# Nineteen turns of a software pipeline in place of twenty, with 32 tokens' keys and values made beside the loop

## The diff under test

- The number of layers with three tiles goes from four to five (`THREE = 5`), so there are 4 + 5 x 3 = 19 turns. A core now delivers 247 tokens, the first core the remaining 319.
- Layer 1 then lacks the keys and values of the 32 tokens ahead of its first tile. They are made beside the loop, once: TensorE projects the 32 tokens in four groups of four heads, each on its own 32 partitions (4 x 32 layout), and squares, rotation, root, scaling, transposes and the store of the values follow in small steps (`side_...`). These are placed in the iterations of the turns around turn 4.
- The root of the norms keeps its sum and its first intermediate in PSUM, in spare columns of bank 6, and has nine steps in place of eight; the clamp of the sums is one instruction with a constant. The first output projection therefore also waits for the root of the next turn.
- GpSimd makes the scaled rotary tables of layers 1 to 5 for one tile at a time, three in place of four.
- The order of steps is new on TensorE, VectorE, GpSimd and ScalarE. On ScalarE (not in the diff shown) the last square and the two copies of values move to the end of an iteration, for the turn g + 3; the scaling of the centred rows stands behind their square; the table load for the exponential stands ahead of the weights' rounding, which is done six turns ahead in place of five; and the carry of keys stands right ahead of the copies of queries.

```diff
 REACH = W + 2
-THREE = 4
-OWN = (NT - 1) * P - (THREE - 1) * REACH - W - 1
+THREE = 5
+OWN = (NT - 1) * P - (THREE - 1) * REACH - 1
 FIRST = SEQ - (CORES - 1) * OWN
 ENDS = [FIRST + OWN * c for c in range(CORES)]
...
 SPLIT_STEP = {FIRST_TILE[L] + j: (L, j) for L in range(1, LAYERS) for j in range(PARTS)}
+SIDE_LAYER = LAYERS - THREE
+SIDE = FIRST_TILE[SIDE_LAYER]
+SIDE_CHAIN = SIDE - 1
+SIDE_HEADS = H // NW
+SIDE_COLS = SIDE_HEADS * DH
+SIDE_BANK = 7
 EDGE = N - FIRST
 EDGE_TILE = EDGE // P
...
 SEED_BITS = 0x3FFFFFFF
 SEED_SCALE = 2.0 ** 62.4375
-THIRD_A = 2.0 ** 100, (0.375 * SEED_SCALE ** 5) ** 0.5 / 2.0 ** 100
-THIRD_B = -1.2515 * SEED_SCALE ** 3 / (0.375 * SEED_SCALE ** 5) ** 0.5
-THIRD_C = 1.8765 * SEED_SCALE
 THIRD = 0.375 * SEED_SCALE, -1.2515 * SEED_SCALE, 1.8765 * SEED_SCALE
-RSQRT_OPS = 8
+RSQRT_OPS = 9
...
 QK_BANK = Q_BANK + K_BANK
-GATE_BANK, A_BANK, Y2_BANK, Y_BANK, CEN_BANK, SPREAD_BANK, NORM_BANK = 4, 7, 7, 6, 6, 6, 5
+ROOT_BANK, ROOT_COL = 6, 384
+GATE_BANK, A_BANK, Y2_BANK, Y_BANK, CEN_BANK, SPREAD_BANK = 4, 7, 7, 6, 6, 6
 CEN_COL, BC_COL, Y_COL, Y2_COL = 0, 128, 256, 384
...
+
+            def store_side_v():
+
+                sp.wait_ge(side_copied, 1)
+                for a in range(NW):
+                    dst = v_scr[P:P + W, :].rearrange("t (h g c) -> g t h c", h=2, g=NW)[a]
+                    sp.dma_start(dst, side_v[W * a:W * a + W, :].rearrange("t (h c) -> t h c", h=2)).then_inc(side_stored, 16)
+                sp.wait_ge(side_stored, 16 * NW)
...
-                pool.tensor_tensor(tabl[L % 2][:, r, :], tab[:, r, :], scl[:, L:L + 1, :].broadcast_to([P, 2, 4 * DH]), ALU.mult).then_inc(tabs_ready, 1)
+            def tables(L, first, n):
+
+                if L > 1:
+                    pool.wait_ge(rotated, 4 * (INDEX[(L - 2, first)] + 1))
+                r = slice(first, first + n)
+                pool.tensor_tensor(tabl[L % 2][:, r, :], tab[:, r, :], scl[:, L:L + 1, :].broadcast_to([P, n, 4 * DH]), ALU.mult).then_inc(tabs_ready, 1)
+
+            def side_tables(g):
+
+                if g == SIDE:
+                    pool.wait_ge(in_tabs, 16)
+                    pool.tensor_tensor(tabs[:, :], tabs[:, :], scl[:, SIDE_LAYER, 2 * DH:4 * DH], ALU.mult).then_inc(side_table, 1)
+
+            def side_add(g, x):
+
+                if g == SIDE:
+                    uh = side_u[:, :].rearrange("p (h d) -> p h d", d=DH)
+                    th = side_tr[:, :, :].rearrange("p s (h d) -> p s h d", d=DH)
+                    pool.wait_ge(side_rotated, 1)
+                    lo, hi = slice(32 * x, 32 * x + 32), slice(32 - 32 * x, 64 - 32 * x)
+                    pool.tensor_tensor(uh[:, :, lo], th[:, 0, :, lo], th[:, 1, :, hi], ALU.add).then_inc(side_added, 1)
+
+            def side_scale(g):
+
+                if g == SIDE:
+                    pool.wait_ge(inv_ready, SIDE_CHAIN + 1)
+                    pool.wait_ge(side_added, 2)
+                    x = side_u[:, :].rearrange("p (h d) -> p h d", d=DH)
+                    pool.tensor_tensor(x, x, rn[:, SIDE_CHAIN % 2, 2 * H:].unsqueeze(2).broadcast_to([P, SIDE_HEADS, DH]), ALU.mult).then_inc(side_unit, 1)
             def add_halves(g, j, x):
...
+            def side_square(g):
+                if g == SIDE:
+                    act.wait_ge(side_projected, 1)
+                    act.activation(side_sq[:, :], ps[:, SIDE_BANK, 0:SIDE_COLS], ACT.Square).then_inc(side_squared, 1)
+
+            def side_evac_v(g):
+                if g == SIDE:
+                    act.wait_ge(side_projected, 1)
+                    act.activation(side_v[:, :], ps[:, SIDE_BANK, SIDE_COLS:2 * SIDE_COLS], ACT.Copy).then_inc(side_copied, 1)
+
+            def side_evac_k(g):
+                if g == SIDE:
+                    act.wait_ge(side_trans, 1)
+                    act.wait_ge(scored, 2 * g)
+                    for a in range(2):
+                        r = slice(DH * a, DH * a + DH)
+                        keys = kT[r, a, :, 0:W].rearrange("p (g j) n -> p j g n", j=2)
+                        act.activation(keys, ps[r, SIDE_BANK, 0:2 * P].rearrange("p (j g n) -> p j g n", j=2, n=W), ACT.Copy).then_inc(side_evac, 1)
...
+            def side_project(g):
+
+                if g == SIDE:
+                    pe.wait_ge(in_wqkv[1], 32)
+                    pe.wait_ge(in_wqkv[2], 32)
+                    pe.wait_ge(f_x, 2 * (SIDE - 3))
+                    x = xT[:, 1 + P - W:1 + P]
+                    v3 = wraw[:, 2 * INNER:3 * INNER].rearrange("p (h g c) -> p g h c", h=2, g=NW)
+                    for i in range(NW):
+                        mm = pe.matmul(ps[W * i:W * i + W, SIDE_BANK, 0:SIDE_COLS], x, wraw[:, INNER + SIDE_COLS * i:INNER + SIDE_COLS * i + SIDE_COLS], start=True, stop=True)
+                    for i in range(NW):
+                        mm = pe.matmul(ps[W * i:W * i + W, SIDE_BANK, SIDE_COLS:2 * SIDE_COLS], x, v3[:, i], start=True, stop=True)
+                    mm.then_inc(side_projected, 1)
+
+            def side_transpose(g):
+
+                if g == SIDE:
+                    pe.wait_ge(side_unit, 1)
+                    pe.wait_ge(f_x, 2 * (SIDE - 1))
+                    for j in range(2):
+                        mm = pe.transpose(ps[:, SIDE_BANK, P * j:P * j + P], side_u[:, P * j:P * j + P], ident)
+                    mm.then_inc(side_trans, 1)
+
...
                 pe.wait_ge(k_evac, 4 * g + 2 * b + 2)
+                if g == SIDE:
+                    pe.wait_ge(side_evac, 2)
                 pe.wait_ge(q_evac, 2 * g + b + 1)
...
+                    if g + 1 < G:
+                        pe.wait_ge(inv_ready, g + 2)
                 for k in range(4 * b, 4 * b + 4):
                     mm = pe.matmul(ps[:, Y_BANK, Y_COL:Y_COL + P], wo[L % 2][:, k, :], oT[:, k, :], start=(k == 0), stop=(k == HP - 1))
...
+                    if g == SIDE - 3:
+                        pe.wait_ge(side_copied, 1)
+                        pe.wait_ge(side_squared, 1)
+                        pe.wait_ge(side_rotated, 1)
+                    if g == SIDE - 1:
+                        pe.wait_ge(side_evac, 2)
                 elif b == 1:
                     if g + 1 < G:
...
                 pe.transpose(ps[:, j, 0:P], xend[:, j, :], ident).then_inc(back_trans, 1)
             pe.wait_ge(masks_ready, 3)
-            pe.wait_ge(cleared, 7)
-            for g in range(-3, G):
-                if live(g + 2):
-                    project(g + 2, 1)
-                if live(g + 1):
-                    transpose_q(g + 1, 0)
-                    transpose_q(g + 1, 1)
+            pe.wait_ge(cleared, 6)
+            for g in range(-4, G):
                 if live(g + 2):
                     project(g + 2, 2)
+                if live(g):
+                    project_o(g, 0)
                 if live(g + 1):
                     transpose_k(g + 1, 0)
+                if live(g):
+                    project_o(g, 1)
+                if live(g + 2):
+                    project(g + 2, 3)
+                if live(g + 1):
                     transpose_k(g + 1, 1)
                 if live(g):
-                    project_o(g, 1)
+                    ffn_centre(g)
                 if live(g + 1):
                     scores(g + 1, 0)
-                if live(g):
-                    ffn_centre(g)
-                if live(g + 1):
                     scores(g + 1, 1)
                 if live(g):
                     ffn_variance(g)
                 if live(g + 2):
-                    project(g + 2, 3)
                     project(g + 2, 4)
+                    project(g + 2, 5)
                 if live(g):
                     ffn_spread(g)
-                if live(g + 2):
-                    project(g + 2, 5)
+                    ffn_gates(g, 1)
                 if live(g + 1):
                     transpose_p(g + 1, 0)
                 if live(g):
-                    ffn_gates(g, 1)
                     ffn_gates(g, 0)
                 if live(g + 1):
+                    transpose_p(g + 1, 1)
                     values(g + 1, 0)
-                    transpose_p(g + 1, 1)
                 if live(g + 2):
                     mask_scores(g + 2)
                 if live(g):
                     ffn_out(g)
                 if live(g + 1):
+                    values(g + 1, 1)
+                if live(g + 4):
+                    side_project(g + 4)
+                if live(g + 1):
                     transpose_o(g + 1, 0)
-                    values(g + 1, 1)
-                    project_o(g + 1, 0)
                 if live(g + 3):
                     project(g + 3, 0)
                 if live(g + 1):
                     transpose_o(g + 1, 1)
+                if live(g + 3):
+                    project(g + 3, 1)
+                if live(g + 2):
+                    side_transpose(g + 2)
+                    transpose_q(g + 2, 0)
+                    transpose_q(g + 2, 1)
             for j in range(OUT_TILES):
                 back(j)
...
```

(166 more changed lines are left out.)

67 lines of the change are left out of this document (37 added, 30 removed).

## The program it belongs to

```python
def attn_layer(x, Wqkv, qs, ksc, Wo):          # 16 heads of 64
    q, k, v = split(x @ Wqkv)
    q = l2norm(q) * qs;  k = l2norm(k) * ksc
    q = q * cos * scale + rotate_half(q) * sin * scale
    k = k * cos / scale + rotate_half(k) * sin / scale
    out = local_attention(q, k, v)             # own window and the one before
    return out @ Wo

def ffn_layer(x, g, bln, W1, b1, W2, b2):
    xn = (x - mu) / sqrt(var + 1e-05) * g + bln
    a, gate = split(xn @ W1 + b1)
    return a * gelu(gate) @ W2 + b2

for i in range(6):
    x = attn_layer(shift_tokens(x), ...) + x   # half the channels come
    x = ffn_layer(shift_tokens(x), ...) + x    # from the token before
```

## Where the time went without the edit

| | before |
|---|---|
| median of 3 runs | 487.44 us (487.09 to 487.73) |
| the profiled execution's own time | 485.84 us |
| span of its slowest core | 484.2 us |
| TensorE busy | 421.8 us, 87% |
| VectorE busy | 361.3 us, 75% |
| ScalarE busy | 332.8 us, 69% |
| GpSimd busy | 325.1 us, 67% |
| TensorE's granted clock, mean of a core | 0.931 to 0.944 |
| chain that ended last | TensorE 52%, GpSimd 21%, waiting for nothing shown 12%, VectorE 8%, ScalarE 5% |

### One profiled run, no edit

The page is one execution under the profiler, slowest core; times in us unless marked ns, Lnnn a source line. Parts: engine busy times, 40 slices in busy tenths (PEclk is TensorE's granted clock), DMA queues, the critical chain, the costliest instruction groups (busy, mean ns, idle before and its releaser), DMA issues.

```text
span 484.2 us, 12088 instructions; the slowest of 8 cores (480.5 to 484.2 us)
## 1 busy us (share of the span) xinstructions
PE 421.8 (87%) x4599; PEld 334.5 (69%) x4599; DVE 361.3 (75%) x799; ACT 332.8 (69%) x598; POOL 325.1 (67%) x241
## 2 busy tenths in 40 slices
PE   3768387999999998998989989899899999999675
PEld 2545265787787786776867768777677787787564
DVE  4797766668878788788777887888878878878332
ACT  2652044279887897797767977889778788887652
POOL 6268247486966867969758697696796876756200
PEclk9997577799999999999989999999999999999995
DMA  6861714142562653533517445175152542241300
GB/s 171 233 231 50 199 43 89 44 89 69 107 150 80 123 137 129 132 106 114 132 45 195 125 114 139 57 208 148 72 131 87 154 115 78 56 131 46 87 1 16
DMA packets 24775, 53.66 MB, mean 111 GB/s; under 512 B 2800, under 2 KB 7024, under 8 KB 24720
## 3 DMA queue, kind: packets, MB, share of 16 engines
q1 hardware_dynamic: 24720, 52.91, 40.8%
HBM read 42.08 MB, written 10.81 MB: 109 GB/s over the span
## 4 chain that ended last, share of the span: by engine, by line
PE 52%; POOL 21%; issue 12%; DVE 8%; ACT 5%; DMA 1%; SPq 0%; POOLq 0%; DVEq 0%
PE ps L811 11%; PE ps L818 10%; POOL u L376 7%; PE ps L864 6%; PE ps L926 6%; PE ps L906 6%; POOL u L389 5%; PE ps L965 4%; POOL sq L382 3%; PE ps L974 2%; ACT pr L571 2%; POOL tabl L367 2%; DMA tr<-in_x 1%; POOL frs L394 1%; POOL fdiag L399 1%
## 5 line engine op out<-in xcount | busy, mean ns | idle before, releaser
L1248 DVE TENSOR_TENSOR tr<-ps,tabl 128x1024 f32<-128x1024 f32 x80 | 96.2, 1222 | 40.2 <-ACT sq L541 40.1
L389 POOL TENSOR_TENSOR u<-u,rn 128x1024 f32<-128x1024 f32 x40 | 75.4, 1906 | 75.5 <-DVE rn L1055 75.5
L376 POOL TENSOR_TENSOR u<-tr 128x512 f32<-128x512 f32 x80 | 101.0, 1279 | 10.4 <-DVE tr L1248 10.4
L541 ACT ACTIVATE sq<-ps 128x512 f32<-128x512 f32 x80 | 47.9, 599 | 52.5 <-PE ps L811 50.4
L811 PE MATMUL ps<-whi,xs 128*128 128x512 f32 x240 | 77.7, 406 | 0.0
L811 PE MATMUL ps<-wlo,xs 128*128 128x512 f32 x120 | 57.4, 478 | 6.0 <-DVE xs L1235 2.9
L567 ACT ACT_TABLE_LOAD x40 | 51.3, 1283 | 0.7
L811 PEld LDWEIGHTS ps<-whi,xs 128*128 128x128 f32 x240 | 47.1, 196 | 6.7
L382 POOL TENSOR_TENSOR sq<-sq 128x1024 f32<-128x1024 f32 x20 | 47.6, 2379 | 3.9 <-ACT sq L541 3.9
L563 ACT ACTIVATE kT<-ps 64x512 f32<-64x512 f32 x80 | 47.2, 590 | 2.3 <-PE ps L818 0.8
L926 PE MATMUL ps<-od,wo 128*128 128x128 f32 x320 | 44.4, 282 | 0.8 <-ACT od L581 0.7
(11 more groups left out here) (186 smaller groups left out, 836.2 us busy)
## 6 DMA issues: line engine op xcount, KB each, us to landing
vf<-v_scratch SPq DMA_DIRECT2D x80, 256.0 KB, 5.2
v_scratch<-vs SPq DMA_DIRECT2D x20, 512.0 KB, 2.7
wraw<-in_wqkv SPq DMA_DIRECT2D x18, 512.0 KB, 8.1
wo<-in_wo SPq DMA_DIRECT2D x6, 512.0 KB, 8.0
w<-in_w SPq DMA_DIRECT2D x6, 341.0 KB, 8.8
w<-in_w SPq DMA_DIRECT2D x6, 192.0 KB, 8.8
od<-in_w SPq DMA_DIRECT2D x3, 341.0 KB, 4.4
tr<-in_x SPq DMA_DIRECT2D x3, 256.0 KB, 7.6
```

Of the source, the lines that this page charges most:

```text
L376: pool.tensor_tensor(uh[:, j, :, :, lo], th[:, j, :, 0, :, lo], th[:, j, :, 1, :, hi], ALU.add).then_inc(added, 1)
L389: pool.tensor_tensor(x, x, rn[:, g % 2, j * H:(j + 1) * H].unsqueeze(2).broadcast_to([P, H, DH]), ALU.mult).then_inc((q_normed, k_normed)[ ...
L541: act.activation(sq[:, c * 512:c * 512 + 512], ps[:, QK_BANK[c], :], ACT.Square).then_inc(squared, 1)
L1248: v.tensor_tensor(tr[:, c, :, :].rearrange("p s (h d) -> p s h d", d=DH), q, cs, ALU.mult).then_inc(rotated, 1)
```

## Expected

TensorE, busy 87% of the span, was taken to set the pace. 487.4 - 19.5 (one turn) + 1.5 (side work) - 2 (new order) = 467.4, say 467 us; range 457 to 475 us.

## Timing with the edit

The edit saved 3.6% of the run time.

| | before | changed |
|---|---|---|
| median | 487.37 us (486.77 to 489.81, 10 runs) | 470.04 us (468.29 to 472.07, 9 runs) |
| ratio | 1 | 0.9639, 95% interval 0.9618 to 0.966 |
| the profiled execution's own time | 485.84 us | 467.5 us |
| span of its slowest core | 484.2 us | 465.7 us |

The account below looks back on a forecast made before the run.

Parts of the forecast that it names:

- TensorE sets the pace and one turn is worth one beat, 19.5 us: Whole loop: TensorE, busy 87% of the span, sets an almost even beat; one turn fewer takes off 19.5 us.
- The side work costs 1.5 us: Projections, transposes and small steps for the 32 tokens, once: 0.5 to 1 us of TensorE, plus 1.5 us with waits.
- The two sides of the new order are even, with a small gain, minus 2 us: Step order in each turn: uncovered waits against better interleaving, minus 0.1 us a turn, 2 us in all.
- its two costs: New order: VectorE's 0.28 us normalisation uncovered behind the spread product; fewer projections between variance product and spread.
- What was hoped for in return: New order: output projections and transposes interleaved, two projections ahead of the exponential, whose waits summed to 4.2 us.
- The strongest way to the other side, 1.1 us more a turn: Every turn: naked round trips add 1.1 us, 21 us in all, ending at 490 us; chance of slower 0.04.

## Review

### Why the kernel became 17 us faster, and where the prediction was off

The main cause is the turn that is gone: with 19 turns in place of 20 and nothing else changed (two lines, the old order, the 32 tokens' keys and values left out), the kernel took 467.99 us against 485.9 us on the same chip, ratio 0.9627, and the whole change measures 0.9639. Everything else that the change did gains nothing: with new order, root and tables but still 20 turns the kernel took 487.4 us, ratio 1.002 (0.9999 to 1.0042).

The forecast was 467 us, range 457 to 475 us; measured were 470.04 us, so the gain was 17.3 us where 20.4 us were expected. Term by term:

- *TensorE sets the pace and one turn is worth one beat, 19.5 us.* The mechanism was right, the size was off in the trace: the turn alone gave 17.5 us in the intervals between the scalings. By the measured time it gave 18.1 us, whose 95% interval, 16.5 to 19.8 us, does not rule out 19.5. This is the first mis-sized term. 19.5 us was the mean over all turns, with the two longest at the start (21.0 and 20.3 to 21.5 us) and one outlier of 22.1 us in it. What left the schedule was none of these. Layer 1 had four turns for three portions of weights and two tables; with three turns none of them is a short one: two intervals of 18.6 and 18.8 us went and one of 19.5 us came in. Where GpSimd had to prepare weights and a table in the same turn, TensorE waited 0.8 to 1.0 us for the diagonal of the inverse deviations; where one of them was missing it did not wait for the diagonal, and waited some 0.4 us for the exponential.
- *The side work costs 1.5 us.* It was 0.8 us: the third interval was 20.3 us with it and 19.5 us without. The forecast counted eight products of 256 columns as half the columns of 32 small products that took 1.08 us. These are 16 products of 128 columns with two records each, so the columns are the same, and the side products took 1.0 us, as this says. In the time the side work did not show (ratio 0.9639 with it, 0.9638 without).
- *The two sides of the new order are even, with a small gain, minus 2 us.* This is the term that was off by most. With 20 turns the new order measured plus 1.0 us (0 to 2.0). Of its two costs one was named rightly: the gates' products behind the spread wait 0.38 us in each turn. The other, 0.43 us for the diagonal, was expected from fewer projections between the variance and the spread product, but there are two in either order; the larger part comes from VectorE, which reads the variance 0.32 us later than before because the second row maximum now stands ahead of it. What was hoped for in return came only in part: the wait of 4.2 us for the exponential went, but a layer that prepares the next one's weights takes 58.1 us in either order (19.1 + 19.5 + 19.5, and 19.5 + 19.3 + 19.3). And the short turns, 18.6 to 18.9 us, became 19.3 us too, which was not counted: the last three intervals of the loop lost 0.7, 0.4 and 0.4 us. The start gave 1 to 2 us back.
- *The strongest way to the other side, 1.1 us more a turn.* Two waits of that kind do cost 0.8 us a turn, but 0.8 us of waits a turn stood in the old order as well (some 15 us in 16 turns, one outlier of 2.1 us included). With TensorE freed of both waits, its feed-forward products reading the identity, the kernel took 0.9404 of the kernel before, 11.4 us less than the changed one. The interval fell by 0.3 us only, 5.2 us in all, since the exponential and the copy of its transposes ended 0.4 and 0.2 us later than TensorE needed them. The drain gave 3.5 us on one core, and 2 to 3 us are not traced to a step.

So the turn was put some 1.4 us too high (by the measured time) and the order 3 us too good, against 0.7 us too much for the side work: 3.7 us together, where the sum missed by 3.0 us.

Whether the root in PSUM, the smaller tables and the order would each show a gain or a loss by itself was not tried; together they measure 0 to 2.0 us of loss. What differs is the worth of a turn: in the new order a removed turn gives 19.2 us of intervals, in the old one 17.5 us, because all turns cost the same. Even so, at 19 turns the old order sums to 308.1 us without the first two intervals and the new one, without its side work, to 309.6 us, so the evenness makes up for half of what the order costs in short turns (3.2 us at 20 turns, 1.5 us at 19).

### What to carry to other kernels

When a turn of a pipeline is removed, price it by the turns that leave and the ones whose work becomes denser, not by the mean: work for the next layer that is shared out over the turns of a layer does not shrink with them, and the turn that had little of it is what goes. A wait that is seen in some turns only marks the long turns; an order that spreads it over all turns makes the schedule even, and need not make it shorter. Before a wait is put down to the steps between two products of the critical engine, look at what stands ahead of the hand-over on the other engine: here one reduction of 0.69 us did. And a wait of 0.8 us a turn in the critical engine is an upper bound of what can be had in the loop: here 0.3 us came back before the next wait took over, while the drain, where nothing overlaps, gave 3.5 us more.

### What was not expected of the hardware

TensorE sometimes stops for 1 to 2.4 us, waiting for nothing that the profile shows. In the changed kernel without side work core 2 has one interval of 24.6 us, cores 3, 7 and 6 have 22.3, 21.7 and 20.6 us in the same place, and cores 0, 1 and 5 have 19.5 us. In each of five profiles such pauses fall in one turn of the run, and on every core with a pause of 0.9 us or more at the same instruction; which cores it hits differs from run to run. TensorE's timeline on core 2, then on core 3, then on core 7 of the new order with 20 turns:

```profile
242.29 2.18 PE L971 MATMUL ps<-kT,qT 128*32 128x128 f32 x60
246.82 0.41 PE L971 MATMUL ps<-kT,qT 128*32 128x128 f32 x4 [2.35 <-issue]
```

```profile
246.65 0.41 PE L971 MATMUL ps<-kT,qT 128*32 128x128 f32 x4 [2.35 <-issue]
```

```profile
245.19 0.41 PE L971 MATMUL ps<-kT,qT 128*32 128x128 f32 x4 [1.88 <-issue]
```

The windows of 2 us (PE, PEld, DVE, ACT, POOL busy, granted clock, DMA share, GB/s), on core 2:

```profile
242.00:244.00 2.00, 1.97 (x59) 1.58 (x60) 1.71 (x2) 1.86 (x5) 1.67 (x1) 1.00 1.03 270
244.00:246.00 2.00, 0.47 (x16) 0.20 (x4) 0.13 (x1) 0.00 (x0) 0.70 (x1) 1.00 1.00 385
246.00:248.00 2.00, 1.18 (x9) 0.90 (x10) 0.72 (x2) 0.00 (x0) 0.00 (x0) 1.00 0.38 143
248.00:250.00 2.00, 1.85 (x7) 1.02 (x5) 1.23 (x2) 1.26 (x3) 1.79 (x3) 0.65 0.03 12
250.00:252.00 2.00, 1.62 (x8) 1.37 (x7) 1.72 (x3) 1.98 (x2) 2.00 (x3) 0.50 0.60 244
```

The same on core 3 behind its pause, and on core 7 of the new order with 20 turns in its pause:

```profile
248.00:250.00 2.00, 1.36 (x6) 0.67 (x4) 1.26 (x2) 1.69 (x3) 1.90 (x3) 1.00 0.03 11
250.00:252.00 2.00, 1.85 (x16) 1.85 (x17) 2.00 (x3) 1.97 (x4) 2.00 (x3) 1.00 0.65 262
```

```profile
244.00:246.00 2.00, 0.81 (x7) 0.61 (x8) 0.35 (x1) 0.00 (x0) 0.00 (x0) 1.00 0.00 0
```

Here TensorE stops inside a run of score products. On core 2 the granted clock falls to 0.50 after the pause, the lower of its two levels, 1.2 GHz, and the interval is 5.1 us too long, twice the pause. On core 3, with a pause of the same 2.35 us, the clock stays at 1.00 and the interval is 2.8 us too long. The Trainium skill, "TensorE: Matmul & The Clock Gate", Part 1, says that the lower rate is the default and activity lifts it; core 2 agrees with that, and core 3 shows that a pause of this length need not bring the clock down. Why TensorE stopped is open. That it is always the same instruction would fit a late instruction fetch, but nothing here shows one. Full DMA engines are not needed for it: their share was 1.00 at the pause of core 2 and 0.00 in the window of the last row, in which the later part of that core's pause lies. The slowest of eight cores counts, so one paused core is enough to lengthen a run. The kernel before had such a pause too, 2.06 us on its slowest core in the turn of 22.1 us.

The clamp of the sums was a surprise too. With the bound as a column operand and a second operation it took 620 ns as median (232 to 1191) on 128x32 elements, with the bound as a constant and one operation 184 ns. It was no wait for anything the profile names, and the total did not show it. The new form also writes to PSUM and not back to its input, so there are three differences, and which of them did it was not tried.
